# Cross-attention of a decoder layer: two low-part subtractions move from VectorE to GpSimd

## What was changed

The two subtractions leave VectorE's list. GpSimd takes `x1_low(b + 1)` ahead of its four normalisations and `keys_low(b + 1)` behind them. GpSimd's loop over the steps now takes two steps in a pass, so that the buffer of the keys is known. Those of element 0 stay on VectorE.

```diff
@@ VectorE
             def cross_step(b, p):
                 first, final = isinstance(b, int) and b == 0, isinstance(b, int) and b == B - 1
-                if not final:
-                    x1_low(b + 1)
                 xsum_rec(b, 0)
                 xmax_sub(b, 2)
                 xsum_rec(b, 1)
@@
                 if not first:
                     residual2(b - 1)
                 if not final:
-                    keys_low(b + 1, 1 - p)
                     xmax_sub(b + 1, 0)
                 if not first:
                     x2_write(b - 1)
@@ GpSimd
-            def cross_step(b):
-                first = isinstance(b, int) and b == 0
+            def x1_low(b):
+                pool.wait_ge(x1_hi_ready, b + 1)
+                pool.tensor_tensor(x1_lo[:], x1[:, bass.ds(b, 1)].rearrange("s o d -> s (o d)"), x1_hi[:].bitcast(F32), ALU.subtract).then_inc(x1_lo_ready, 1)
+
+            def keys_low(b, p):
+                pool.wait_ge(keys_hi_ready, b + 1)
+                pool.tensor_tensor(keys_lo[p][:], keys[:].rearrange("c h k -> c (h k)"), keys_hi[p][:].bitcast(F32), ALU.subtract).then_inc(keys_lo_ready, 1)
+
+            def cross_step(b, p):
+                first, final = isinstance(b, int) and b == 0, isinstance(b, int) and b == B - 1
+                if not final:
+                    x1_low(b + 1)
                 for t in range(4):
                     xnormalise(b, t)
+                if not final:
+                    keys_low(b + 1, 1 - p)
                 if not first:
                     rstd_2(b - 1)
                     x2_keep(b - 1)
@@
-            cross_step(0)
+            cross_step(0, 0)
             pool.wait_ge(w_in, 16)
             load_weights(T["experts"][0], 0)
-            with pool.Fori(1, HB + 1) as b:
-                cross_step(b)
+            with pool.Fori(0, HB // 2) as i:
+                cross_step(i * 2 + 1, 1)
+                cross_step(i * 2 + 2, 0)
             pool.wait_ge(w_in, 32)
             load_weights(T["experts"][1], 1)
             for b in range(HB + 1, B):
-                cross_step(b)
+                cross_step(b, b % 2)
                 if b == HB + 1:
                     pool.wait_ge(rows_ready, 1)
                 for j in range(TOPK):
                     scatter(b - HB - 1, j)
```

## The program it belongs to

```python
x = _layernorm(x + self_attention(x, w_qkv, w_o))
x = _layernorm(x + cross(x, ctx, ctx, ...))
x = _layernorm(x + experts(x, ...))            # 16 experts, top 4, one shared

def cross(query, key, value, Wq, bq, Wk, bk, Wv, bv, proj_k, proj_v, Wm, bm):
    # D, N, H, K = 128, 512, 16, 32; 1x1 convolutions over D (the 128 axis); HD = 8
    q = Wq @ query + bq; k = Wk @ key + bk; v = Wv @ value + bv
    k = einsum('bdn,nk->bdk', k, proj_k)
    v = einsum('bdn,nk->bdk', v, proj_v)
    scores = einsum('bdhn,bdhk->bhnk', q, k) / HD ** 0.5
    prob = softmax(scores)
    x = einsum('bhnk,bdhk->bdhn', prob, v)
    return Wm @ x + bm
```

## The kernel as it stood

| | before |
|---|---|
| time, median of 3 runs (range) | 774.47 us (770.26 to 776.51) |
| the profiled execution's own time | 774.1 us |
| its span in the profile | 772.5 us |
| mean granted TensorE clock | 0.878 |
| PE / DVE / ACT / POOL busy over the span | 591.7 / 418.2 / 263.2 / 175.7 us |
| DVE busy, 289 to 305 us (a cross step) | 14.47 of 16 us |
| POOL busy, 289 to 305 us | 5.87 of 16 us |

### One profiled run, no edit

One profiled execution on the slowest core, in us unless ns is written; L12 is line 12 of the kernel. 1 busy time (PEld: TensorE's weight loads), 2 busy tenths in 40 slices (PEclk: granted clock), 3 DMA queues, 4 the chain that ended last, 5 costly groups with the idle time before them and its releaser, 6 DMA issues.

```text
span 772.5 us, 11825 instructions
## 1 busy us (share of the span) xinstructions
PE 591.7 (77%) x2966; PEld 405.3 (52%) x2982; DVE 418.2 (54%) x878; ACT 263.2 (34%) x493; POOL 175.7 (23%) x209
## 2 busy tenths in 40 slices
PE   3688889898668777588865443898888969997694
PEld 3555555554345554356532332676666747776231
DVE  3565676756337888857874753443443436322143
ACT  3143433434213444413442003343443546332000
POOL 0022333323212333301555250000000000000772
PEclk9777999999786979998787866899999999999699
DMA  6010100000003200710112185325536444332673
GB/s 225 13 52 16 30 25 5 15 17 15 16 1 123 97 14 14 249 77 1 55 55 110 64 317 191 136 83 178 175 94 230 163 165 163 109 97 80 180 236 129
DMA packets 31907, 77.49 MB, mean 100 GB/s; under 512 B 5506, under 2 KB 7172, under 8 KB 30212
## 3 DMA queue, kind: packets, MB, share of 16 engines
q1 hardware_dynamic: 25028, 41.46, 15.8%
q0 software_dynamic: 6848, 35.66, 13.5%
HBM read 47.74 MB, written 29.10 MB: 99 GB/s over the span
## 4 chain that ended last, share of the span: by engine, by line
PE 47%; DVE 12%; issue 11%; DMA 10%; POOL 8%; SPq 5%; ACT 5%; ACTq 1%; DVEq 0%; POOLq 0%
PE pair L458 7%; PE pair L459 6%; PE pair L460 5%; DMA xs_in<-dispatched 4%; DMA w_raw<-in_experts 3%; PE pair L848 2%; PE qkv_ps L458 2%; POOL gathered L1828 2%; PE qkv_ps L460 2%; PE qkv_ps L459 2%; SPq L411 2%; PE out_a L458 2%; PE pair L496 2%; PE pair L534 2%; ACT probs L1483 1%
## 5 line engine op out<-in xcount | busy, mean ns | idle before, releaser
L458 PE MATMUL pair<-w_lo,xsT_hi 128*128 (+1 forms) x160 | 70.7, 442 | 11.2 <-DVE w_lo L1314 8.9
L459 PE MATMUL pair<-w_hi,xsT_lo 128*128 (+1 forms) x160 | 66.4, 415 | 0.0
L460 PE MATMUL pair<-w_hi,xsT_hi 128*128 (+1 forms) x160 | 66.3, 414 | 0.0
L1719 POOL TENSOR_SCALAR_AFFINE_SELECT probs<-probs 128x1024 f32<-128x1024 f32 x32 | 36.1, 1128 | 94.3 <-ACT probs L1483 94.3
L1314 DVE TENSOR_TENSOR w_lo<-w_raw,w_hi (+1 forms) x72 | 45.5, 686 | 21.1 <-ACT w_hi L1614 20.0
L969 DVE TENSOR_REDUCE neg_max<-pair 128x8 f32<-128x1024 f32 x32 | 39.1, 1222 | 30.2 <-PE pair L512 30.2
L1381 DVE TENSOR_TENSOR z<-silu_g,pair 128x256 f32<-128x256 f32 x39 | 16.4, 421 | 70.0 <-ACT silu_g L1666 69.6
L1745 POOL TENSOR_TENSOR xprob<-xprob,xrec 128x512 f32<-128x512 f32 x32 | 33.4, 1050 | 88.9 <-DVE xrec L1104 88.8
L1766 POOL DMA_DIRECT2D w_raw<-in_experts x11 | 6.1, 553 | 174.4 <-issue 174.4
L1614 ACT CAST w_hi<-w_raw (+1 forms) x72 | 39.9, 620 | 16.5 <-DMA w_raw<-in_experts 13.1
L458 PEld LDWEIGHTS pair<-w_lo,xsT_hi 128*128 128x128 f32 x160 | 32.1, 201 | 23.7 <-issue 17.8
(11 more groups left out here) (331 smaller groups left out, 1416.4 us busy)
## 6 DMA issues: line engine op xcount, KB each, us to landing
w_raw<-in_experts POOLq DMA_DIRECT2D x11, 1536.0 KB, 7.2
xs_in<-dispatched SPq DMA_DIRECT2D x41, 256.0 KB, 2.7
slot_results<-y_sb SPq DMA_DIRECT2D x38, 256.0 KB, 2.0
dispatched<-zeros SPq DMA_DIRECT2D x17, 256.0 KB, 2.9
slot_results<-zeros SPq DMA_DIRECT2D x16, 256.0 KB, 2.3
xT<-in_xT SPq DMA_DIRECT2D x8, 256.0 KB, 2.7
x_in<-in_x SPq DMA_DIRECT2D x8, 256.0 KB, 2.7
ctxT<-in_ctxT SPq DMA_DIRECT2D x8, 256.0 KB, 2.7
```

Source lines behind the costliest of these rows:

```text
L458: pe.matmul(out, stat_hi, mov_lo, start=start, stop=False)
L459: pe.matmul(out, stat_lo, mov_hi, start=False, stop=False)
L460: return pe.matmul(out, stat_hi, mov_hi, start=False, stop=stop)
L1719: pool.affine_select(out=pr, in_=pr, pattern=[[0, 2 * REP], [1, 128]], compare_op=ALU.is_ge, fill=0.0, base=0, channel_multiplier=-1).then ...
```

## Measured

Run time went up by 0.75%.

| | before | changed |
|---|---|---|
| time, median of 22 runs (range) | 774.54 us (770.26 to 780.28) | 779.92 us (776.96 to 786.3) |
| ratio, 95% interval | | 1.0075 (1.0058 to 1.0093) |
| span of the profiled execution | 772.5 us | 782.4 us |
| DVE / POOL busy over the span | 418.2 / 175.7 us | 412.3 / 190.9 us |
| mean granted TensorE clock | 0.878 | 0.858 |

A forecast was written before the change was run, and what follows sets the result against it. The prediction took VectorE as nearly full in full-clock cross steps and TensorE as the chain in slower ones. Its terms, -5.2 (steps 1, 3, 4, 5), -0.4 (steps 0, 2) and +2.3 (step 6), gave -3.3 us: 771.2 us, range 766.5 to 776.

The forecast's parts named there:

- The gain from the keys: Head of a cross step: keys_lo ends near 267.3 and not 267.98, so the first score product starts about 0.7 us earlier.
- VectorE's relief by x1_lo: Full-clock cross steps 1, 3, 4, 5: VectorE starts its sums 0.6 us earlier; with the keys 1.3 us a step.
- x1_lo 0.4 us later at the most: Query input: GpSimd ends at the latest near 294.7, VectorE ended at 294.31, so TensorE's query product comes 0.4 us later.
- The scatters in step 6: Step 6: x1_lo behind four scatters ends near 379.2, not 376.58; query product 2.6 us later, keys return at most 0.3.
- The named rival: Cross steps: later x1_lo costs 2.8 us, VectorE's earlier sums buy nothing, scatters cost 2.6, keys return 1.4: 778.5 us.

## Looking back

### Why the prediction of 771.2 us was wrong

The prediction saw the change as a shift of work off a full VectorE with small prices, -3.3 us in all. The measured time was 779.92 us, 5.4 us above the kernel before.

**The main cause.** x1_lo, the low part of the query input, stands at the head of each cross step (one step per batch element, 0 to 7), with TensorE idle in front of it, and on GpSimd it comes later: for being slower (1.26 to 1.40 us against 0.69), and in step 6 for standing behind four scatters. TensorE's waits for it grew from 10.2 to 17.5 us, and behind the longer ones TensorE was more often granted the lower of its two levels, 1.2 GHz: in the cross stage of the profiles for some 62 us against 47 (an estimate from the granted clock). Two runs show this: with x1_lo made one step early on the same engine the kernel took 768.2 us, 11.7 us less than the changed one; and with x1_lo left as late as it was but the wait filled with matmuls that nothing reads, it took 774.1 us, 5.8 us less. With the other subtraction, the keys' low part, already on GpSimd (769.3 us), the move of x1_lo cost 10.6 us; filling the waits gave back 5.8 of them, which is put down to the lower clock behind them, with an uncertainty of some 3 us. The same filling gave the kernel before nothing, 774.1 against 774.3 us, so with the waits filled in both kernels the change costs nothing. The Trainium skill, on the page "TensorE: Matmul & The Clock Gate", Part 1, says that the low level is the default and that activity releases it. The traces agree: with the waits filled steps 2 to 4 had granted clocks of 1.00, with the waits open 0.75, 0.81 and 0.75, and the median clock of an execution rose from 0.862 to 0.8825.

**The gain from the keys (right, too small).** The prediction had keys_lo, the low part of the masked keys, ready 0.7 us earlier per step, since GpSimd comes to it as its high part is ready while VectorE had two operations of the residual in front. It was so: it started 0.07 us after the high part. With this half of the change alone the kernel took 769.3 us, 4.9 us under the kernel before, where the prediction's terms for the keys come to about 3 (0.7 us in each of four steps and 0.3 in step 6).

**VectorE's relief by x1_lo (right only at the full clock).** The forecast was 1.3 us a step for both subtractions at the full clock. Step 1, at 1.00 in both profiles, went from 16.00 to 14.67 us: 1.3. In steps 2 and 4 it was less: with the waits filled in both kernels, 18.16 us became 17.38. ScalarE's weight casts hold back the high part there in either kernel, which may be why; no run tests it. The step of the prediction that failed is the assumption that the steps which had the full clock would keep it, with its price for a later x1_lo as a delay alone. Steps 3 and 4 had 1.00 before and 0.81 and 0.75 after, and went from 16.51 and 18.13 to 17.67 and 20.10 us: 3.1 us lost where 2.6 us were booked as gained. Step 0 was booked at 0.2 us gained and was 3.5 us longer in the changed profile; in the kernel with only the last x1_lo on VectorE, which has the same code there, it was 0.4 us shorter than before, so how much of that the change causes stays open.

**"x1_lo 0.4 us later at the most" (wrong in size).** That was a bound from VectorE's start and the duration of a normalisation, 1.03 us. The subtraction took 1.27 us, 1.38 to 1.40 in steps 2 and 4, and TensorE's wait grew from 2.97 to 3.49 and from 1.09 to 1.61 us, 0.5 us each. As a delay this is small. But in step 3 the clock did not fall within 1.5 us behind the waits of 1.09 us in either kernel with x1_lo on VectorE (in one it fell some 5 us later, for 3 us), and did so behind those of 1.61 to 1.71 us in all three with it on GpSimd. The Trainium skill's page "GPSIMD Engine Reference", section 3.1, has a two-input add of 2048 float32 elements on GpSimd take 1.96 times as long as on VectorE; the trace has 1.27 against 0.69 or 0.66, 1.8 to 1.9 times.

**The scatters in step 6 (mechanism right, too small).** In step 6 GpSimd issues four indirect DMAs ahead of x1_lo. The prediction had TensorE's query product 2.6 us later behind them; the wait grew by 2.8 us, from 2.35 to 5.16. But with this one x1_lo put back on VectorE the kernel took 774.2 us, 5.7 us less. So taking back one operation out of fourteen removes the net loss: without it the change as a whole makes no difference (774.2 against 774.3 us). 2.8 of the 5.7 us are traced to step 6, which took 17.15 us and not 19.93 at nearly the same clock (0.90 and 0.91); where the other 2.9 come from stays open, and they are barely clear of noise.

**The named rival**, the prediction's own strongest way to a slower kernel, had the query product setting the pace and 778.5 us. Its direction was right, its terms were not: the keys gave 4.9 and not 1.4 us, and the delays cost 10.6 us and not 5.4, as it too priced each wait by its length and not by the clock behind it.

In one sum, by medians: the keys -4.9 us against 774.2, x1_lo in step 6 +5.7 (779.9 against 774.2), x1_lo in the other steps about +4.9 (774.2 against 769.3). The sum closes by its making, as each term is a difference of two of the same four medians. x1_lo alone, with the keys left on VectorE, cost 8.7 us and not 10.6, which is within the noise of the few executions. The 5.8 us given back by filling and the 5.7 us of step 6 overlap in a way that no run parts.

### What to carry to other kernels

Before work is moved to a slower, idle engine, look at who waits for its result: an operation with slack behind it (here the keys) can move, one at the head of a step with TensorE already idle in front of it cannot, unless its inputs are made earlier. Read the granted clock of each step together with the idle time ahead of it: a wait that grew by half a microsecond, from 1.09 to 1.61 us, came with the lower clock behind it, and then the price is more than the wait. And read the target engine's list over all steps, the unusual ones too: the one step with DMA issues in front of the moved operation cost 5.7 us, the other six together 4.9.

### What was not expected of the hardware

- A subtraction of two 128x512 float32 tiles into an fp32r tile took 1.27 us on GpSimd, a multiplication of the same size by a repeated 128x16 operand 1.05 us, and the subtraction took 1.38 to 1.40 us in steps 2 and 4. There its first 0.3 us at most overlapped VectorE's last weight subtraction; what made it longer was not tested. VectorE's own subtraction was 0.66 to 0.69 us.
- The same self-attention code ended between 233.6 and 239.5 us in eight profiles, with stretches at either clock level in different places. A single pair of profiles, here 9.9 us apart, can thus not price a change of 5 us; the medians of many runs can, and the length of the changed stage only roughly, as step 0 with the same code took 18.7 and 14.8 us in two kernels.
- The clock does not follow the waits one to one. In the kernel before it stayed at 1.00 behind a wait of 2.97 us in step 4 and fell behind one of 2.97 us in step 2; in the kernel with the early x1_lo it fell in places with no wait for x1_lo ahead of them.
- A longer wait does not always end in a longer low stretch: after the wait of 5.16 us in step 6 the granted clock was back at 1.00 within some 3 us, while after 2.35 us before the change it stayed at 0.50 for about 9 us, and after 2.34 us in the kernel with only the last x1_lo on VectorE for about 3 us. With the wait of 5.16 us in the kernel with only x1_lo moved it stayed low for some 9 us.
